# A GNN layer on eight cores: tiles 48 to 59 of the adjacency matrix fetched by bank instead of as pairs of whole tiles

## What was changed

Two more groups of six tiles, 48 to 53 and 54 to 59, are cut by bank as those from 60 on are. In place of 12 pieces in six transfers of 1280 KB, they come as 16 pieces in 16 transfers: for each group three of 2 tiles by 512 columns for bank 0 (512 KB), three for bank 1, and two of 3 tiles by 226 columns for bank 2 (339 KB). The bytes are the same, and so are the matmuls. The points at which the last two groups of h are made, and that from which the window shrinks, are given anew in the new count of pieces.

```diff
-BY_BANK = {60: ((2, 2, 2), (2, 2, 2), (3, 3)), 66: ((2, 2, 2), (2, 2, 2), (3, 3)), 72: ((2, 2, 2), (2, 2, 2), (3, 2, 1))}
+BY_BANK = {48: ((2, 2, 2), (2, 2, 2), (3, 3)), 54: ((2, 2, 2), (2, 2, 2), (3, 3)), 60: ((2, 2, 2), (2, 2, 2), (3, 3)), 66: ((2, 2, 2), (2, 2, 2), (3, 3)), 72: ((2, 2, 2), (2, 2, 2), (3, 2, 1))}
 WHOLE_TILES = min(BY_BANK)
...
 A_UNITS, HIGH_UNITS, LOW_UNITS = 12, 8, 6
 LAST_UNITS = 8
-SHRINK_FROM = 54
+SHRINK_FROM = 56
...
 LOAD_BEFORE = [0, 6, 18, 26, 34, 42]
 H_BEFORE = [0, 3, 8, 10, 15, 22, 24, 30, 32, 38, 41, 46, 49]
-BIAS_AFTER = [None, 4, 9, 13, 17, 24, 25, 31, 34, 38, 44, 50, 56]
-H_AFTER = [None, 5, 12, 14, 19, 27, 31, 37, 43, 49, 55, 61, 67]
+BIAS_AFTER = [None, 4, 9, 13, 17, 24, 25, 31, 34, 38, 44, 51, 59]
+H_AFTER = [None, 5, 12, 14, 19, 27, 31, 37, 43, 49, 57, 65, 73]
```

## What the kernel has to compute

```python
def reference(x, adj, item_feat, W_item, b_item, W_user, b_user):
    u = jnp.maximum(_layernorm(x, axis=-1), 0.0)      # 10000 x 128
    h = item_feat @ W_item.T + b_item                 # 10000 x 128
    b = u @ W_user.T + b_user                         # 10000 x 128
    return x + jax.nn.relu(adj @ h + b)               # adj: 10000 x 10000, float32
```

## Where the time went without the edit

| what | before |
|---|---|
| time, median of 3 runs | 181.65 us (181.56 to 181.74) |
| the profiled execution's own time | 181.58 us |
| its span (the slowest core; all cores 178.4 to 179.9) | 179.9 us |
| TensorE busy | 166.3 us (92%), 898 matmuls |
| VectorE busy | 144.7 us (80%) |
| ScalarE busy | 111.0 us (62%) |
| DMA, read from HBM | 55.95 MB, 315 GB/s over the span |
| chain that ended last | PE 71%, DMA 19%, DVE 2% |
| granted TensorE clock, cores | 0.978 to 0.981 |

### Profiler output for the unedited kernel

How to read it: one execution, slowest core, us unless ns; L and a number is a source line. 1 busy time by engine, 2 the same in 40 slices (tenths; PEclk the granted TensorE clock), 3 DMA queues, 4 the chain that set the end, 5 groups by cost and what they waited for, 6 DMA issues and landing times.

```text
span 179.9 us, 2437 instructions; the slowest of 8 cores (178.4 to 179.9 us)
## 1 busy us (share of the span) xinstructions
PE 166.3 (92%) x898; PEld 140.6 (78%) x898; DVE 144.7 (80%) x154; ACT 111.0 (62%) x109; POOL 0.7 (0%) x6
## 2 busy tenths in 40 slices
PE   6539399999999999999999998999999999999992
PEld 4428288788888888888888886878888888889872
DVE  3358499779997997797959874998979999876792
ACT  3051574989394855658358627776576968666750
POOL 1000000000000000000000000000000000000000
PEclk9987969999999999999999999999999999999999
DMA  5999999999999999999999999999999999999822
GB/s 145 259 320 332 329 345 336 334 336 361 328 341 337 348 341 338 345 333 348 335 342 323 335 337 336 351 343 333 333 353 340 333 308 307 335 314 336 307 77 84
DMA packets 9883, 56.74 MB, mean 315 GB/s; under 512 B 1120, under 2 KB 1664, under 8 KB 6160
## 3 DMA queue, kind: packets, MB, share of 16 engines
q1 hardware_dynamic: 9872, 56.59, 94.1%
HBM read 55.95 MB, written 0.64 MB: 315 GB/s over the span
## 4 chain that ended last, share of the span: by engine, by line
PE 71%; DMA 19%; DVE 2%; issue 2%; SPq 2%; ACT 1%; DVEq 0%
PE sums L538 61%; DMA a_ring<-adj_blocks 19%; PE h_ps L531 8%; ACT high_ring L379 1%; PE sums L616 1%; DVE low_ring L442 1%; SPq L346 1%; DVE h_low L434 1%; DVE h_sum L427 1%; PE h_ps L571 0%; SPq L338 0%; SPq L353 0%; PE sums L610 0%; SPq L352 0%; SPq L351 0%
## 5 line engine op out<-in xcount | busy, mean ns | idle before, releaser
L442 DVE TENSOR_TENSOR low_ring<-a_ring,high_ring 128x1250 fp32r<-128x1250 f32 (+3 forms) x85 | 111.7, 1350 | 22.6 <-ACT high_ring L379 22.4
L379 ACT ACTIVATE high_ring<-a_ring 128x1250 fp32r<-128x1250 f32 (+3 forms) x85 | 95.0, 1157 | 49.3 <-DMA a_ring<-adj_blocks 49.0
L538 PE MATMUL sums<-high_ring,h_high 128*128 128x512 f32 (+1 forms) x234 | 60.7, 363 | 8.0 <-ACT high_ring L379 8.0
L538 PE MATMUL sums<-low_ring,h_high 128*128 128x512 f32 (+1 forms) x234 | 59.9, 361 | 0.3 <-DVE low_ring L442 0.3
L538 PE MATMUL sums<-high_ring,h_low 128*128 128x512 f32 (+1 forms) x234 | 59.4, 358 | 0.0
L538 PEld LDWEIGHTS sums<-high_ring,h_high 128*128 128x128 f32 x234 | 39.1, 191 | 14.9 <-issue 8.7
L538 PEld LDWEIGHTS sums<-low_ring,h_high 128*128 128x128 f32 x234 | 39.1, 192 | 8.7 <-DVE low_ring L442 1.8
L538 PEld LDWEIGHTS sums<-high_ring,h_low 128*128 128x128 f32 x234 | 39.0, 191 | 7.1
L531 PE MATMUL h_ps<-first,item_ring 128*128 128x128 f32 x144 | 19.1, 286 | 0.0
L531 PEld LDWEIGHTS h_ps<-first,item_ring 128*128 128x128 f32 x144 | 18.1, 202 | 0.6
L372 ACT ACTIVATE h_high<-h_sum 128x768 fp32r<-128x768 f32 x13 | 10.8, 833 | 12.4 <-DVE h_sum L427 12.4
(11 more groups left out here) (36 smaller groups left out, 21.0 us busy)
## 6 DMA issues: line engine op xcount, KB each, us to landing
a_ring<-adj_blocks SPq DMA_DIRECT2D x19, 1280.0 KB, 18.2
a_ring<-adj_blocks SPq DMA_DIRECT2D x18, 512.0 KB, 8.5
a_ring<-adj_blocks SPq DMA_DIRECT2D x5, 1228.0 KB, 18.4
a_ring<-adj_blocks SPq DMA_DIRECT2D x5, 1152.0 KB, 18.4
item_ring<-item_groups SPq DMA_DIRECT2D x6, 768.0 KB, 14.0
a_ring<-adj_blocks SPq DMA_DIRECT2D x5, 339.0 KB, 9.2
a_ring<-adj_blocks SPq DMA_DIRECT2D x2, 640.0 KB, 9.8
xr<-x_rows SPq DMA_DIRECT2D x1, 640.0 KB, 12.6
```

The costliest lines, as they stand in the source:

```text
L379: nc.scalar.activation(ring(high_ring, HIGH_UNITS, i), raw(i), ACT.Copy).then_inc(high_done, 1)
L442: nc.vector.tensor_tensor(ring(low_ring, LOW_UNITS, i), raw(i), ring(high_ring, HIGH_UNITS, i).bitcast(F32), ALU.subtract).then_inc(low_do ...
L538: return nc.tensor.matmul(sums[b][:, 0:WIDTHS[b]], weights[:, at:at + HID], moving[:, lo:hi], start=start, stop=stop)
```

## Forecast, written ahead of the run

The prediction took TensorE to bound the kernel from about 118 us, with transfers full throughout. It summed 181.65 us + 1.0 for later data - 0.3 for less jitter = 182.35 us, and predicted 182.3 us, range 181.3 to 183.2 us.

## On the chip

Slower: a run takes 0.89% more time than it did.

| what | before | after |
|---|---|---|
| time, median | 181.69 us (181.56 to 181.80, 5 runs) | 183.44 us (182.92 to 184.00, 5 runs) |
| ratio | | 1.0089, 95% interval 1.0071 to 1.0107 |
| the profiled execution's own time, and its span | 181.58 us, 179.9 us | 182.92 us, 181.2 us |
| spans of the eight cores | 178.4 to 179.9 us | 179.6 to 181.2 us |
| DMA packets, MB | 9883, 56.74 | 11324, 56.75 |

Ratios and means over executions leave out two that ran in a slower state of the chip, which the medians count: the one of 184.00 us here, and one of the ten of the kernel with bank order, short transfers and the bytes in flight of before.

A forecast was written before the change was run, and what follows sets the result against it.

The forecast's parts named there:

- TensorE bounds this part, and can't gain from finer grains: From about 118 us TensorE sets the pace, its work unchanged; finer grains of tiles 48 to 59 gain at most about 0.4 us.
- the only wait left there is 0.39 us: In the TensorE stretch from about 118 us, one wait remains: 0.39 us for VectorE at 172.6 us.
- Short rows cost transfer rate: With queues full, pieces by bank arrive at 324 GB/s against 338 for whole pairs: 23.7 us against 22.7 for tiles 48 to 59.
- The last load lands about 1.0 us later, and nearly all of that reaches the end: Tiles 48 to 59 delay the last load about 1.0 us; TensorE's lead is used up near the end, so nearly all counts.
- A credit of 0.2 to 0.3 us for less jitter: Finer grains were to take away some jitter, set against the delay: 0.2 to 0.3 us, entered as 0.3.
- the forecast loss of 0.7 us: Net of the whole sum: 1.0 us of delay less 0.3 us of jitter, from 181.65 to 182.35 us.
- VectorE and ScalarE stay off the path: Each gets four more instructions, off the path as long as they keep ahead; no time was added for them.

## Looking back

### Why the forecast had the direction right and the size wrong

**The main cause.** The change fetches the same 7.68 MB of tiles 48 to 59 in rows of 4096 and 2712 bytes in place of 9 to 10 KB, on DMA engines that have no idle time. More and shorter packets carried fewer bytes per us (329 GB/s against 338 from 120 to 140 us, mean of the eight cores), the data of everything behind them came later, and TensorE had no lead left with which to hide that. What shows it: with the transfers alone cut, and all work of the engines as before, the kernel was slower by 0.54% (0.28 to 0.81%); with all the engine work of the change, but with the long transfers kept, it took the time of the kernel before (ratio 1.0005, 0.9985 to 1.0025). That the rows count, and not only the number of transfers, is shown by a kernel that fetched these tiles in 7 transfers of 4096-byte rows, against 6 before: 0.52% slower (0.30 to 0.74%). The packet records agree: a core received its 37th to 46th megabyte, which hold these tiles, in 29.16 us before and in 29.34 us with the bank order and long transfers, but in 29.81 to 29.91 us in the four kernels with rows of 4096 and 2712 bytes, and in 29.70 us with the 7 transfers (mean of eight cores, one execution each).

**TensorE bounds this part, and can't gain from finer grains: right.** Before, the chain that ended last was products from 126.4 to 176.7 us. The bank order with long transfers had a chain of the same kind, from 126.1 to 176.5 us, and the same time. That the only wait left there is 0.39 us held for the slowest core; on two others weight loads already waited for VectorE for 2.3 and 1.7 us in all from 118 us on.

**Short rows cost transfer rate: right.** It was read from the slowest core of the kernel before, whose own pieces by bank came at 324 GB/s against 338 GB/s for the whole tiles; in the mean of its eight cores it is 328 against 339, by which the 7.68 MB would take 0.8 us longer and not 1.0. In the stretch from 120 to 140 us the mean of the eight cores fell from 338 to 329 GB/s with the change, at a DMA share of about 1.00 in both. The Trainium skill, "DMA: Bandwidth & Descriptors", section "Why small descriptors are slow (HBM only)", has a fixed overhead of about 3 cycles for each packet inside the DMA engine, one reason for a loss of this sign. With its 32-byte beats a row of 4096 bytes would lose 3 in 131 and one of 10240 bytes 3 in 323; the difference, an estimate from that page, is 1.4% of these tiles' 22.7 us, 0.3 us. The 7 transfers with 4096-byte rows lost 0.52% of 181.84 us, 0.95 us, and their 37th to 46th megabyte took 0.5 us longer than before, so both measured losses are larger than this estimate; what makes up the rest isn't shown.

**The last load lands about 1.0 us later, and nearly all of that reaches the end: the larger step that failed, as a size.** The measured loss is 1.6 us by the ratio (1.3 to 1.9). The delay was there, and it reached the end: in the profiled executions ScalarE's last batch, which starts when its transfer has landed, came 1.37 us later in the mean of the eight cores, and the last block of VectorE on the slowest core 1.37 us later too. (The mean span of the eight grew by 1.1 us in this pair, so some cores had a little lead left.) But 1.0 us is what the mean core lost. From the first to the last instruction the mean of the eight cores took 179.2 us in 29 executions of the kernel before and 180.2 us in four with the change, 1.0 us more; the slowest of the eight, by which the kernel is timed, went from 180.1 to 181.6 us, 1.6 us more. The sum took its rates from one core and gave the slowest of eight no more than that. Four executions are few; with the transfers alone cut, in nine executions, the mean core lost 0.7 us and the slowest 0.9. Of the 1.37 us only 0.65 us arose while tiles 48 to 59 were received. Where the rest arose isn't shown, and single executions scatter: in that of the bank order with long transfers, which lost no time, the same batch came 0.44 us later than before.

**A credit of 0.2 to 0.3 us for less jitter: failed as well.** It rested on no row, and no run shows it. Every kernel with short transfers was slower, and with the change the weight loads of TensorE waited for VectorE for 1.9 us from 118 us on, where it was 0.7 us before (mean of eight cores). Of the 0.9 us by which the forecast loss of 0.7 us was too small, this credit is 0.3 us, and the delay of the slowest core, 1.6 us in place of 1.0, the other 0.6 us. That the sign was right didn't hang on either.

**VectorE and ScalarE stay off the path: right for the time, though close.** VectorE was busy for 19.7 of the 20 us from 120 to 140 us, from 18.0, and stands on the new chain. But the kernel with the same pieces and long transfers wasn't slower, so this cost nothing that could be measured by itself (ratio 1.0005, 0.9985 to 1.0025). The issue window, which counts pieces and so holds fewer bytes after the change, isn't the main cause either: with the bytes in flight of before, the short transfers in bank order were still 0.71% slower (0.46 to 0.97%).

**What stays open.** The transfers alone bring 0.54% of the 0.89%. The intervals (to 0.81%, and from 0.71%) overlap, so the rest may be none; a small share of the smaller window or of the bank order behind late data was not told apart from noise. Nor was the number of transfers as such: 15 transfers with 4096-byte rows lost 0.68%, 7 with the same rows 0.52%, with overlapping intervals. With the length of the rows their place in HBM changed too, and no run separates the two.

### What to carry to other kernels

Where DMA share stands at 1.00 and the engine behind it has no lead left at the end, count packets: the same bytes in rows of 4096 and 2712 bytes in place of 9 to 10 KB moved 2.7% slower here (329 against 338 GB/s), and the delay reached the end. Where the time is that of the slowest of eight cores, look at all eight: the mean one lost 1.0 us and the slowest 1.6. Pieces for the engines and rows for the DMA needn't be the same thing: a layout that packs pieces one behind another in HBM and in SBUF lets short pieces ride in long rows, and the order by bank then cost nothing that 0.2% of the time would show. And a credit in a sum needs a row like every other term.

### What the runs showed of the hardware

Transfers over part of the partitions were far slower here than their packets' size suggests. The six transfers with rows of 9 to 10 KB, each cut into three of 48, 48 and 32 partitions, made the kernel 8.1% slower (7.6 to 8.5%), with the DMA engines full at 250 GB/s on a core that had 337 before that stretch. In the packet records of all eight cores, 10240-byte packets took 707 ns in the mean from 120 to 130 us, against 488 ns from 40 to 90 us of the same run. The Trainium skill, "DMA: Bandwidth & Descriptors", section "The descriptor swizzle", says that in a transfer of 128 partitions each of the 16 engines writes through one port of SBUF, half of them for partitions 0 to 63 and half for the others. That a transfer of 48 neighbouring partitions puts all engines on fewer ports is an inference from this; no run here shows the ports, and the cause of the slow stretch stays open.

With full DMA engines the time rose in small steps as the rows got shorter, and from a length that one might call long: rows of about 5 KB already took 0.27% of the kernel's time (0.04 to 0.51%, so hardly clear of nothing), and rows of 4 KB 0.52% (0.30 to 0.74%), for 12 of the 78 tiles.
